# A new order of pieces on three engines of a software-pipelined block, with two buffers for turned probabilities and an earlier turning transfer

**Profiler page.** One profiled execution on the slowest core, in us unless ns is written; L12 is line 12 of the kernel. 1 busy time (PEld: TensorE's weight loads), 2 busy tenths in 40 slices (PEclk: granted clock), 3 DMA queues, 4 the chain that ended last, 5 costly groups with the idle time before them and its releaser, 6 DMA issues.

```text
span 1846.4 us, 51408 instructions
## 1 busy us (share of the span) xinstructions
PE 1682.6 (91%) x17188; PEld 1417.8 (77%) x17188; DVE 1313.6 (71%) x4610; ACT 963.2 (52%) x2789; POOL 1017.7 (55%) x1627
## 2 busy tenths in 40 slices
PE   5799999999999999999999999999999997458886
PEld 4588888888888888888888888888888876247775
DVE  5477777777777777777777777777777775446654
ACT  3455555555555555555555555555555554224443
POOL 4125555566566665656665566656655554345555
PEclk8899999999999999999999999999999999679998
DMA  7502111111111111101111111001111112138886
GB/s 226 149 15 56 50 46 42 44 51 39 30 30 28 37 26 43 29 21 30 33 30 30 29 26 26 23 19 28 29 30 26 27 51 74 48 98 204 205 199 135
DMA packets 134336, 108.98 MB, mean 59 GB/s; under 512 B 70559, under 2 KB 123753, under 8 KB 134296
## 3 DMA queue, kind: packets, MB, share of 16 engines
q1 hardware_dynamic: 100504, 89.30, 17.1%
q0 software_dynamic: 33792, 19.17, 5.9%
HBM read 51.63 MB, written 111.84 MB: 89 GB/s over the span
## 4 chain that ended last, share of the span: by engine, by line
PE 47%; issue 13%; ACT 11%; DVE 11%; POOL 9%; DMA 8%; POOLq 0%; DVEq 0%; ACTq 0%; SPq 0%
PE bank L1126 13%; PE bank L1024 9%; DMA out<-ey,aid 7%; ACT p L833 6%; POOL table L636 5%; PE ps_lg L1186 4%; PE ps_pt L1201 3%; PE ps_yo L1142 3%; PE ps_yo L1024 3%; PE ps_tr L1050 3%; PE ps_m L1024 3%; PE bank L1110 3%; ACT xr L769 2%; DVE rmax L1675 2%; POOL rs L652 1%
## 5 line engine op out<-in xcount | busy, mean ns | idle before, releaser
L636 POOL DMA_INDIRECT table<-xs,slot x496 | 503.8, 1016 | 202.6 <-issue 171.9
L833 ACT ACTIVATE p<-ps_lg,rmax 128x77 f32<-128x77 f32 x1024 | 234.8, 352 | 141.1 <-DVE rmax L1675 138.3
L1126 PE MATMUL bank<-h_h,held 128*128 128x256 f16 x2048 | 267.0, 273 | 3.9 <-DVE h_l L1610 2.0
L1126 PE MATMUL bank<-h_l,held 128*128 128x256 f16 x2048 | 266.3, 273 | 0.0
L578 POOL TENSOR_TENSOR pool_pad<-pad_in 128x1 f32<-128x1 f32 x382 | 74.1, 194 | 307.0 <-DVE slot L1755 128.0
L1126 PEld LDWEIGHTS bank<-h_l,held 128*128 128x128 f16 x2048 | 200.6, 98 | 23.8
L1126 PEld LDWEIGHTS bank<-h_h,held 128*128 128x128 f16 x2048 | 195.4, 98 | 29.1 <-issue 4.4
L652 POOL TENSOR_TENSOR rs<-nt,minushalf 128x2 f32<-128x2 f32 x128 | 92.2, 720 | 186.2 <-DVE nt L1572 172.2
L1610 DVE SCALAR_TENSOR_TENSOR h_l<-bank,h_h 128x512 f16<-128x512 f32 x256 | 174.9, 683 | 10.2 <-ACT h_h L814 5.3
L1675 DVE TENSOR_REDUCE rmax<-ps_lg 128x8 f32<-128x616 f32 x128 | 101.7, 795 | 85.7 <-PE ps_lg L1186 84.6
L736 POOL DMA_INDIRECT out<-ey,aid x64 | 98.6, 1541 | 97.4 <-DVE aid L1956 64.7
(11 more groups left out here) (279 smaller groups left out, 4585.6 us busy)
## 6 DMA issues: line engine op xcount, KB each, us to landing
ew<-in_e_wts SPq DMA_DIRECT2D x48, 384.0 KB
table<-xg SPq DMA_DIRECT2D x8, 1284.0 KB, 18.3
xg<-table SPq DMA_DIRECT2D x64, 160.5 KB
xs<-xr SPq DMA_DIRECT2D x31, 320.0 KB, 2.9
x<-in_x SPq DMA_DIRECT2D x32, 256.0 KB
out<-x SPq DMA_DIRECT2D x32, 256.0 KB
table<-xs,slot POOLq DMA_INDIRECT x496
held<-in_e_wts SPq DMA_DIRECT2D x16, 384.0 KB, 4.5
```

Source lines behind the costliest of these rows:

```text
L636: g.indirect_dma_start(out=table, out_offset=bass.IndirectOffsetOnAxis(ap=slots[:, t, k:k + 1], axis=0), in_=rows[:, t, :], in_offset=None ...
L833: ins = a.activation(p32[:, h * S2:(h + 1) * S2], ps_lg[:, h // HB, h % HB * S2:(h % HB + 1) * S2], ACT.Exp, bias=rmax[r % 2][:, h:h + 1])
L1126: ins = mm(two(bank[j % 2])[:, m % 2, :], wb1[:, k, m * P:(m + 1) * P], hp[:, k, :], start=(i == 0 and k == 0), stop=(i == 1 and k == FK - 1))
```

**Starting point.**

| | us |
|---|---|
| three timed runs, median (lowest to highest) | 1850.75 (1850.69 to 1851.63) |
| the profiled execution, its own time | 1848.44 |
| its span | 1846.4 |
| busy: TensorE, VectorE, GpSimd, ScalarE | 1682.6, 1313.6, 1017.7, 963.2 |
| one iteration of the loop (first argmax counts at 461.2, nineteenth at 1326.2, 18 apart) | 48.06 |
| mean granted TensorE clock, as a share of full speed | 0.975 |

**Computes.**

```python
x = x + tanh(g_xattn[0]) * L0_xattn(layernorm(x), ctx, ctx, mask)   # "a": relu attention, 77 keys
x = x + tanh(g_ffn[0])   * L0_ffn(layernorm(x))                     # "b": widths 256 -> 1024 -> 1024 -> 256, weights of +1/-1
x = x + tanh(g_xattn[1]) * L1_xattn(layernorm(x), ctx)              # "c": argmax over 77 keys, then 16-head softmax attention
x = x + tanh(g_ffn[1])   * L1_ffn(layernorm(x))                     # "d": shared expert, and top 8 of 64 experts, capacity 128

def L1_xattn(q, kv):
    qp = q @ Wq.T
    idx = argmax(qp @ kv.T, -1)
    mk, mv = split(kv[idx] @ Wkv.T)
    return softmax(heads(qp) @ mk.T / 4) @ mv, merged @ Wc.T

def L1_ffn(x):
    shared = (silu(x @ Wg) * (x @ Wu)) @ Wdown * sigmoid(x @ shared_gate)
    w, e = top_k(softmax(x @ gate), 8)
    # each row goes to its 8 experts at its position in them (under 128), and the weighted results are summed
```

**Patch.**

- The lists of TensorE, VectorE and ScalarE are in a new order. In block c TensorE makes the logits of quarter r+1 before it turns quarter r's probabilities, and has two pieces of the wide layer b_l1 between, where there was one; the products with the values come later. VectorE has `d_choose` and `b_l1(0)` ahead of the first turned parts, `d_slots` ahead of the last ones, `d_max` later, and one `d_ac` less between `c_qp` and `c_argmax`.
- `pt_h` and `pt_l` have two buffers, taken in turn by quarter. `th` and `ga` shrink from four to two, with a wait on the piece two before.
- SyncE issues the turning transfer of batch n+1 (`turn_x`) ahead of the copy of rows (`pass_rows`), which waits for the choice of experts. The wait for the turned tile's input moves to a semaphore of its own, `xh_ok`.

```diff
-        pt_h, pt_l = sb("pt_h", [P, PC, P], F16), sb("pt_l", [P, PC, P], F16)
+        pt_h = [sb(f"pt_h{i}", [P, PC, P], F16) for i in range(2)]
+        pt_l = [sb(f"pt_l{i}", [P, PC, P], F16) for i in range(2)]
...
             with sp.Fori(3, NB - 2) as n:
-                store_x4(n - 2)
-                pass_rows(n - 2, n + 1)
+                store_x4(n - 2, n + 1)
                 turn_x(n + 1)
+                pass_rows(n - 2)
...
@@ ScalarE, first(n)
                 if on(d):
+                    d_ac(2, d)
                     d_gu(3, d)
                 if on(n):
                     b_l0(0, n)
-                if on(d):
-                    d_ac(2, d)
...
                     b_l0(2, n)
+                    b_l0(3, n)
+                if on(c):
+                    c_vb(c)
                 if on(d):
                     d_route(d)
-                if on(n):
-                    b_l0(3, n)
                 if on(c):
                     c_exp(0, c)
-                    c_vb(c)
                     c_pt(0, c)
                     c_pt(1, c)
+                if on(n):
+                    b_l1(0, n)
+                if on(c):
                     c_exp(1, c)
...
                     c_pt(2, c)
+                    c_exp(2, c)
                     c_pt(3, c)
-                    c_exp(2, c)
...
@@ TensorE, first(n)
                     b_l1(0, n)
                     b_l1(1, n)
                 if on(c):
+                    c_lg(1, c)
                     c_pt(0, c)
-                    c_lg(1, c)
                     c_pt(1, c)
-                if on(n):
-                    b_l1(2, n)
                 if on(m) and early(m):
                     transposes(0, m, xn[0])
-                if on(c):
-                    c_av(0, c)
+                if on(n):
+                    b_l1(2, n)
+                    b_l1(3, n)
+                if on(c):
                     c_lg(2, c)
                     c_pt(2, c)
-                    c_pt(3, c)
-                if on(n):
-                    b_l1(3, n)
                 if on(d):
                     d_cp(d)
                 if on(c):
-                    c_av(1, c)
+                    c_pt(3, c)
+                    c_av(0, c)
+                if on(n):
+                    b_l1(4, n)
+                if on(c):
                     c_lg(3, c)
                     c_pt(4, c)
                     c_pt(5, c)
-                if on(n):
-                    b_l1(4, n)
+                    c_av(1, c)
+                if on(n):
+                    b_l1(5, n)
                 if on(c):
                     c_av(2, c)
-                if on(n):
-                    b_l1(5, n)
-                if on(c):
                     c_pt(6, c)
                     c_pt(7, c)
@@ TensorE, second(n)
                     a_kv(m)
+                    a_vals(m)
                 if on(c):
                     c_av(3, c)
                 if on(m):
-                    a_vals(m)
                     a_s(m)
@@ VectorE, first(n)
                 if on(d):
+                    d_gu(3, d)
                     d_ac(1, d)
-                    d_gu(3, d)
-                    d_max(d)
+                    d_ac(2, d)
                 if on(n):
                     b_l0(0, n)
                 if on(c):
                     c_qp(c)
                 if on(d):
-                    d_ac(2, d)
                     d_ac(3, d)
...
                 if on(d):
+                    d_max(d)
+                if on(c):
+                    c_max(0, c)
+                if on(d):
                     d_x4(d)
-                if on(c):
-                    c_max(0, c)
...
                     c_max(1, c)
+                if on(d):
+                    d_choose(d)
+                if on(n):
+                    b_l1(0, n)
+                if on(c):
                     c_pt(0, c)
                     c_pt(1, c)
-                if on(d):
-                    d_choose(d)
+                    c_max(2, c)
+                    c_norm(0, c)
...
                 if on(d):
                     d_pos(d)
-                if on(d) and not on(n):
-                    d_slots(d)
-                if on(c):
+                if on(c):
+                    c_pt(3, c)
                     c_max(3, c)
                     c_norm(1, c)
                     c_pt(4, c)
                     c_pt(5, c)
-                    c_norm(2, c)
+                if on(d):
+                    d_slots(d)
+                if on(c):
                     c_pt(6, c)
                     c_pt(7, c)
-                if on(d) and on(n):
-                    d_slots(d)
+                    c_norm(2, c)
@@ VectorE, second(n)
-                if on(c):
-                    c_norm(3, c)
                 if on(n):
                     b_l1(1, n)
                 if on(m):
                     a_v(m)
-                if on(n):
-                    b_l1(2, n)
+                if on(c):
+                    c_norm(3, c)
+                    tr_low(4, c, at_l, at_h)
                 if on(m):
                     a_l(m)
-                if on(c):
-                    tr_low(4, c, at_l, at_h)
+                if on(n):
+                    b_l1(2, n)
```

More of the change, by code:

```diff
@@ L235, in build @@
         xs = sb("xs", [P, T2, TW])
-        th = sb("th", [P, IS // P, S])
-        ga = sb("ga", [P, 4, S])
+        th = sb("th", [P, 2, S])
+        ga = sb("ga", [P, 2, S])
         ac = sb("ac", [P, SK, S])
@@ L291, in build @@
         ctx_split, kv_rdy, v_rdy = sem("ctx_split"), sem("kv_rdy"), sem("v_rdy")
-        x1_copied = sem("x1_copied")
+        x1_copied, xh_ok = sem("x1_copied"), sem("xh_ok")
         kp_ev, v_ev, vr_ev, vp_ev = sem("kp_ev"), sem("v_ev"), sem("vr_ev"), sem("vp_ev")
@@ L410, in turn_x, with pass_rows @@
                                        xh[:, :, :, :].rearrange("p a t d -> p (a t d)")).then_inc(xt_in, 16)
-            def pass_rows(b, m=None):
-                if m is not None:
-                    sp.wait_ge(tr_hi[0], m + 1)
+            def pass_rows(b):
                 sp.wait_ge(ch_ok, b + 1)
@@ L419, in pass_rows, with store_x4 @@
                 sp.dma_start(written(b)[0][:, :, 0:XR], xr[:, :, :]).then_inc(xr_out, 16)
-            def store_x4(b):
+            def store_x4(b, m=None):
                 sp.wait_ge(x4_ok, b + 1)
+                if m is not None:
+                    sp.wait_ge(xh_ok, m - 2)
                 sp.dma_start(out[bass.ds(b * S, S)].rearrange("(t p) n -> p t n", p=P), x4[:, :, :]).then_inc(x4_out, 16)
@@ L465, in _ @@
             load_x(3)
-            store_x4(0)
-            pass_rows(0, 3)
+            store_x4(0, 3)
             turn_x(3)
+            pass_rows(0)
             load_ctx(4)
@@ L488, in _ @@
             for b in range(NB - 4, NB - 1):
-                store_x4(b)
-                pass_rows(b, b + 3 if b + 3 < NB else None)
+                store_x4(b, b + 3 if b + 3 < NB else None)
                 if b + 3 < NB:
                     turn_x(b + 3)
+                pass_rows(b)
                 for i in {NB - 4: range(0, 4), NB - 3: range(4, 8), NB - 2: ()}[b]:
@@ L660, in ln_norm @@
                 pool.wait_ge(ln_cf[0], b + 1)
-                w(pool, tr_hi[0], b)
+                if isinstance(b, int) and b <= 3:
+                    w(pool, tr_hi[0], b)
+                else:
+                    pool.wait_ge(xh_ok, b - 3)
                 plain(2)
@@ L673, in ln_norm @@
                     pool.wait_ge(tr_lo[0], b + 1)
-                    g.tensor_tensor(xh[:, 1], xn[0][:, :, :], xh[:, 0], ALU.subtract).then_inc(tr_hi[0], 1)
+                    g.tensor_tensor(xh[:, 1], xn[0][:, :, :], xh[:, 0], ALU.subtract).then_inc(
+                        tr_hi[0] if isinstance(b, int) and b == 2 else xh_ok, 1)
             def body(n):
@@ L838, in c_pt @@
                 blocks = TURNED[k % 2]
-                a.activation(pt_h[:, blocks.start:blocks.stop, :], turned(k), ACT.Copy).then_inc(pt_hi_ok.sem, 1)
+                a.activation(pt_h[k // 2 % 2][:, blocks.start:blocks.stop, :], turned(k), ACT.Copy).then_inc(pt_hi_ok.sem, 1)
             def c_vb(b):
@@ L856, in d_gu @@
                 act.wait_ge(gu_rdy.sem, gu_rdy.nth(j, b))
-                w(act, gu_ac.sem, gu_ac.nth(j, b - 1))
-                a.activation(th[:, j, :], bank[j % 2][:, 0:S], ACT.Tanh, scale=0.5 / WS).then_inc(gu_th.sem, 1)
+                if j < 2:
+                    w(act, gu_ac.sem, gu_ac.nth(j + 2, b - 1))
+                else:
+                    act.wait_ge(gu_ac.sem, gu_ac.nth(j - 2, b))
+                a.activation(th[:, j % 2, :], bank[j % 2][:, 0:S], ACT.Tanh, scale=0.5 / WS).then_inc(gu_th.sem, 1)
             def d_ac(j, b):
@@ L891, in first @@
                     tr_high(0, m, xt0_h)
-                if on(n):
-                    b_l1(0, n)
                 if on(c):
                     c_pt(2, c)
+                    c_exp(2, c)
                     c_pt(3, c)
-                    c_exp(2, c)
```

(60 more changed lines are left out.)

**Predicted.** The prediction took TensorE to bound the loop, with only its gaps to win. It summed 1850.75 - 22 (gaps over about 29 iterations) + 3 (later slots at the end) to about 1832 us, range 1815 to 1848 us.

**Effect.** Run time stayed within half a per cent, up by 0.43%.

| | before | changed |
|---|---|---|
| median of the timed runs, us | 1851.59 (1849.26 to 1854.97, 10 runs) | 1860.16 (1855.41 to 1861.53, 9 runs) |
| ratio to before, 95% interval | | 1.0043 (1.0033 to 1.0053) |
| span of the profiled execution, us | 1846.4 | 1858.9 |
| period of the loop, median, us | 47.93 | 48.17 |
| fifth to 29th argmax counts, us | 269.9 to 1422.1 | 270.9 to 1428.4 |

The change made the kernel slower by 0.43%, where a gain of 1% was forecast. Of the 12.5 us between the two spans, 6.3 us are there at the 29th argmax counts (5.3 of them in the 24 periods from the fifth on), and 5.8 us come in the last three iterations, from the 29th to the last counts (157.3 us, after 151.5).

What follows compares the result with a forecast made beforehand.

Steps and rivals of the forecast that it cites:

- TensorE bounds the loop, and the change can win only its gaps: In the loop: TensorE busy 880.66 of 900 us; winnable are 1.03 us idle an iteration and little hidden beside matmul ends.
- The two gaps close, 0.75 us an iteration, 22 us in all: Closing TensorE's late argmax counts (0.35 us) and third-quarter logits (0.27 us), plus fourth-quarter logits, wins 0.75 us an iteration, 22 us.
- It ends slower if the choice of experts on VectorE holds up the low halves: VectorE's choice of experts delays second turning and quarters' chain by 0.2 us an iteration: about 1860 us; slower: chance 0.11.
- The later slots cost 2 to 4 us at the end of the pipeline: At the pipeline's end VectorE's slots, before GpSimd's scatters, come behind the third quarter's low halves, costing 2 to 4 us once.
- The earlier turning transfer counts as nothing: SyncE's turning transfer, issued earlier, was given no gain in the sum, since no wait for it shows.

**Why the prediction was wrong.**

**The main cause.** TensorE's completions are reported late beside GpSimd's scatters, and the new order brought the pieces on which the next ones hang under the scatters. In the changed kernel 106 of 843 completions between 450 and 1350 us are over 0.2 us late, by 111.0 us in sum; before it were 93, by 46.3 us, and they held TensorE up less: its wait before the argmax counts (0.36 us an iteration) is the largest that went when the scatters were left out. With every scatter replaced by a tiny operation, which leaves out the routing of rows to the experts, none is late, and the new order is the faster one, in one execution of each: 1751.29 us against 1774.8 us for the old order, a period of 45.99 us against 46.69 us. With scatters it is 48.17 against 47.93 us. So the scatters cost the old order 1.24 us an iteration and the new one 2.18 us, and that difference of 0.94 us is more than the 0.70 us that the order wins. It lies in TensorE's idle time: 1.67 for 1.03 us an iteration with scatters, none for 0.38 us without.

Two places carry it, and each is shown by moving one thing in the changed kernel, after which it is no longer slower than the kernel before on the same chip. The two moves were not tried together.

- The division of the first quarter waits on VectorE for an attention product that is reported 1.7 us late, and the low halves for the next turning stand behind it. With this division moved behind the next low half the kernel took 1824.17 us, a ratio to before of 0.9910, where the change as it was had 1.0043. The product was still 1.7 us late; nothing that TensorE needs stood behind it any more.
- The slots, made earlier, start a pair of scatters 2.4 us earlier in the iteration (821.11 less 799.19 for the logits' start before; 820.89 less 801.40 after), just as keys, values and the last attention product complete; the keys come 1.2 us late, and TensorE waits 1.0 us before the scores. With only this pair of scatters started later on GpSimd the kernel took 1834.43 us, ratio 0.9964. Moving the slots back behind the last low halves took the same wait away, but the last division then stood behind the slots and TensorE waited 0.7 us for it: 1850.35 us, ratio 1.0022. The order of TensorE's own pieces there isn't the cause: with the values put back behind the last attention product the wait stayed, 1860.73 us, ratio 1.0066.

**"TensorE bounds the loop, and the change can win only its gaps" was right.** TensorE was busy 880.66 of 900 us. The gaps had part of their cause in the scatters: without them even the old order has 7.2 us of idle time in 900, not 19.3.

**"The two gaps close, 0.75 us an iteration, 22 us in all" was right about the gaps, and its size agrees with the scatter-free runs partly by luck.** The counts start without a wait, the third quarter's logits too; the listed waits that went are 0.63 us an iteration. Without scatters the new order wins 0.70 us an iteration and 23.5 us in all, close to the forecast, but made up otherwise: the old order has no wait before the counts then, only 0.28 us before the logits and 0.38 us of idle time in all, and the other 0.32 us come out of the time that counts as busy.

**The step that failed is a term missing from the sum.** It took the hand-over from a matmul to its reader as prompt, whatever GpSimd does, and so had no price for what the new order puts under scatters; the scatters cost the new order 2.18 us an iteration, and the old one 1.24 us. The profile before held a sign of this: scatters take 503.8 us on GpSimd, and VectorE's argmax began after 0.39 us of idle time that was put down to nothing ("issue"), 0.8 us after the scores had been made:

```profile
795.94 0.24 DVE L1637 MAX8 am<-ps_tr 128x8 f32<-128x77 f32 x1 [0.39 <-issue]
```

The prediction moved the slots in its sum at the end of the pipeline alone, and did not ask what they start in the loop.

**"It ends slower if the choice of experts on VectorE holds up the low halves" had the right outcome and place, with the wrong cause, and its 1860 us agree with the measured 1860.16 us by luck.** It added 0.2 us an iteration and 3 us for the slots; measured were 0.24 us an iteration, nothing for the slots, and 5.8 us in the last three iterations that it didn't have. The low halves were late, but behind the division. With the choice of experts left where it was and the division moved, TensorE's waits for low halves (12.2 us in 19 iterations) are gone.

**"The later slots cost 2 to 4 us at the end of the pipeline" was wrong.** They are 5.5 us later against the last argmax counts (22.1 for 16.6 us), but from those counts to the first expert it is 75.1 us for 75.2 us. The 5.8 us lost at the end lie before that, in the last three iterations (157.3 us from the 29th counts to the last, after 151.5). They too hang on the scatters: with the one pair started later that stretch took 151.4 us, with the first division moved 155.1 us, and without scatters the new order is the shorter one there (136.5 us, the old order 138.6). TensorE's granted clock from 1520 to 1560 us is 0.90 of full speed in the changed kernel, and was 1.00 before; it fell to 0.90 from 1530 to 1540 us, where TensorE was busy 6.4 of 10 us, and was 1.00 in the 10 us before, where it was busy 9.6. Which part of the 5.8 us is the clock's stays open.

**"The earlier turning transfer counts as nothing"** wasn't tried alone. No trace shows a wait for it in the loop.

**What stays open.** Why a scatter delays the report isn't shown. The runs show when it happens and that it vanishes with the scatters, not whether it is the writing of descriptors, their transfers or the path of the semaphores. That VectorE's and ScalarE's completions stay prompt beside the same scatters (none of 1630 and 793 over 0.02 us late) says that of these three engines the delay is TensorE's alone.

The Trainium skill's page "TensorE: Matmul & The Clock Gate", in "The cost: per-tile semaphore tail", gives for matmuls that run as tiles of the array a tail of 25 ns, and 4.7 ns a tile and 26.3 ns an increment on top. For one tile with one increment that makes 56 ns, an estimate from the page's figures. Away from scatters this trace has less: most rises come within 0.02 us of the modelled end (467 of the 487 that end over 1.4 us after a scatter's start, in the kernel before; the latest 0.11 us). The 1.7 us beside a scatter is nothing that this rule has.

The Trainium skill's page "GPSIMD Engine Reference", in "When to use GPSIMD", says that GpSimd's cores generate the descriptors of such a transfer and ring the doorbells. Each scatter takes 0.97 to 1.25 us on GpSimd here, in which work of that kind would find room, and no run here shows which part of it matters.

**What to carry to other kernels.**

When pieces are reordered in a pipeline whose GpSimd issues indirect transfers, draw the scatters into the timeline beside the matmuls, and look in the trace for readers that are idle though their matmul has ended: idle times put down to "remote" or "issue" are such signs. Put pieces that others wait for at once away from scatters, and in an in-order list keep a wait for such a piece behind the work that the bounding engine needs next. An order that wins with prompt hand-overs can lose with the real ones, so measure it with and without the disturbing transfers before it is given up.

**What the runs showed of the hardware that was not expected.**

- A matmul that ended up to 1.4 us after the start of a GpSimd scatter (each 0.97 to 1.25 us long, 0.99 in the median) could have its semaphore raised 0.2 to 1.9 us late; within 450 to 1350 us this hit 93 of 811 completions before and 106 of 843 after, and 0 of 886 and 0 of 901 without scatters. Not all near a scatter are hit: with the pair at 811.65 and 813.02 the two turned parts at 812.0 and 812.4 were reported at once.
- VectorE and ScalarE have no such delay beside the same scatters: 0 of 1630 and 0 of 793 completions over 0.02 us late in the changed kernel, 603 and 411 of them within 1.4 us of a scatter's start.
- The sum of the delays doesn't set the time. With 109 late completions the kernel with the first division moved was the fastest of those that route the rows (ratio 0.9910), and with 57 the kernel with the slots back was still slower than before (1.0022).
- The matmuls themselves go on meanwhile. While the first attention product's rise was outstanding, from 812.77 to 814.46, TensorE ran the 16 matmuls behind it in 1.75 us, as long as they take elsewhere in the loop.
- Scatters cost the loop more than the waits that the profile names: leaving them out took 1.24 us from a period in which the listed waits of TensorE were 0.75 us (14.1 us in 19 iterations), and 0.28 us of these stayed without scatters.
